# Tokens times fused weight as a 2x2 block product with seven products instead of eight

### What is the reference?

```python
def cond(x):                        # weight 1024x1024, adapter rank 16
    base = einsum('bsi,oi->bso', x, weight) + bias
    low = einsum('bsi,bri->bsr', x, lora_a_weights[adapter_id])
    delta = einsum('bsr,bor->bso', low, lora_b_weights[adapter_id])
    return base + scale[:, None, None] * delta
def ffn(x):                         # base_w 1024x1024, E, K, R = 8, 2, 16
    gate_logits = einsum('bsd,ed->bse', x, gate_w)
    weights, selected = top_k(gate_logits, 2)
    weights = softmax(weights, axis=2)
    result = einsum('bsd,od->bso', x, base_w) + base_b
    w_full = sum(one_hot(selected, 8) * weights[..., None], axis=2)
    low = einsum('bsd,erd->ebsr', x, lora_A)
    return result + 2.0 * einsum('ebsr,eor,bse->bso', low, lora_B, w_full)
out = x + ffn(cond(x))
```

### What was edited?

The 1160 columns of the fused weight are cut into 240 direct ones (experts' A, gate, 104 of the output) and two halves of 460 that a 2x2 block product covers: rows are the two token tiles of a batch row, the contraction is cut into two halves of 512, the columns into two halves of 460. Seven products (the form with four sums on either side) stand in for eight. One product is 12 matmuls of 460 columns (4 contraction tiles, 3 passes); the direct columns, with the adapter's 16, take 24 matmuls of 256 columns for each token tile. VectorE forms the four sums of token quadrants for each batch row and adds three products that are shared between outputs into the residual; ScalarE copies one of them out of PSUM. The four differences of weight quadrants are formed once from PSUM in stage A, so its row tiles come in the order 0, 4, 1, 5, ... and its blocks are 240, 460 and 460 wide. Two more things differ: the ninth row tile's stationary operand is stored in the order in which it is read (before, it was read with a stride of eight elements), and lbf, the experts' B, has a buffer of its own.

```diff
...
+HALF = 460
+DIRECT = W - 2 * HALF
+BLOCKS = [(0, DIRECT), (DIRECT, DIRECT + HALF), (DIRECT + HALF, W)]
+GD = R + DIRECT
 LORA = slice(R, R + ER)
 GATE = slice(R + ER, R + EG)
+OUTS = [(0, DIRECT - EG), (DIRECT - EG, DIRECT - EG + HALF), (DIRECT - EG + HALF, D)]
...
+B11, B21, B22, T1, T2, T3, T4 = range(7)
+A11, A12, A21, A22, S2, S3, S4 = range(7)
+S1 = A21
...
+D_BANK = (3, 4)
+BANK_A, BANK_D, BANK_C, BANK_B = 5, 0, 1, 2
...
+def row_tile_of(n):
+    return n // 2 + HT * (n % 2)
+def block_at(n, q):
+    return (0, 2, 1)[q] if n % 2 and n < KT else q
...
+        raw_a11, raw_a12 = (x_raw[0][:, n, :] for n in range(2))
+        raw_a21, raw_a22 = (x_raw[1][:, n, :] for n in range(2))
+        raw_s1, raw_s3, raw_s2, raw_s4 = raw_a22, raw_a21, raw_a11, raw_a12
+        QUADRANTS = [(A11, raw_a11), (A12, raw_a12), (A21, raw_a21), (A22, raw_a22)]
...
+        lora_b_raw = wc_raw[:].rearrange("p (c k) -> p k c", k=KT)
+        def lora_b_parts(part):
+            return wc_hl[0][:, part, :].rearrange("p (k c) -> p k c", k=KT)
...
+            for n in range(KT):
+                if n < 2:
+                    row_tile_high(n)
+                evacuate_high(n)
+                if 2 <= n < KT - 2:
+                    row_tile_high(n)
+                if n == KT - 2:
+                    act.wait_ge(s_wcr, 16 * (KT - 1))
+                    split_high(act, lora_b_parts(HI), lora_b_raw).then_inc(s_chi, 1)
+                if n in (1, 3):
+                    for kind in (T1, T3, T2, T4):
+                        difference_high(kind, n // 2)
...
+            def batch(b, first=False, last=False):
+                token_stack_high(b, 0)
+                sum_high(b, S3, raw_s3, 2)
+                sum_high(b, S2, raw_s2, 3)
+                stack_copy(b, 0)
+                token_stack_high(b, 1)
+                sum_high(b, S4, raw_s4, 4)
+                sum_high(b, S1, raw_s1, 4)
+                stack_copy(b, 1)
+                act.wait_ge(s_prod, PRODS * b + 1)
+                act.activation(u1[:], half_sums(BANK_A), ACT.Copy).then_inc(s_u1, 1)
+                gate_exp(b, 0)
+                gate_exp(b, 1)
+                weighted_high(b, 0)
+                weighted_high(b, 1)
+                if first:
+                    act.wait_ge(s_lbr, 16)
+                    split_high(act, lbf_hl[:, HI, :], lbf_raw[:]).then_inc(s_lbh, 1)
+                if not last:
+                    for n, (kind, raw) in enumerate(QUADRANTS):
+                        if n % 2 == 0:
+                            act.wait_ge(s_x[n // 2], 16 * b + 32)
+                        act.wait_ge(s_prod, PRODS * b + (1, 5, 5, 6)[n])
+                        x_quadrant_high(kind, raw)
...
+            def evacuate_low(n):
+                odd, mt = n % 2, row_tile_of(n)
+                j = mt % HT
+                before = 5 * (n // 2) + 2 * odd
+                direct, direct_high = gd[:, LO, mt, R:GD], gd[:, HI, mt, R:GD]
+                dve.wait_ge(s_ghi, before + 1)
+                split_low(dve, direct, block_sums(odd, 0), direct_high).then_inc(s_free, 1)
+                if not odd:
+                    dve.wait_ge(s_ghi, before + 2)
+                    split_low(dve, operand(B11, j, LO), block_sums(odd, 1), operand(B11, j, HI)).then_inc(s_free, 1)
+                    dve.wait_ge(s_raw, 2 * j + 2)
+                    dve.tensor_tensor(t_buffer(T1, j), block_sums(odd, 2), t_buffer(T1, j), ALU.subtract).then_inc(s_free, 1)
+                    return
+                dve.wait_ge(s_ghi, before + 2)
+                dve.tensor_tensor(t_buffer(T3, j), block_sums(odd, 2), t_buffer(T3, j), ALU.subtract).then_inc(s_tf, 1)
+                dve.wait_ge(s_free, 2 * NB * j + 3)
+                dve.tensor_tensor(t_buffer(T2, j), block_sums(odd, 2), t_buffer(T1, j), ALU.subtract).then_inc(s_tf, 1)
+                split_low(dve, operand(B22, j, LO), block_sums(odd, 2), operand(B22, j, HI)).then_inc(s_free, 1)
+                dve.wait_ge(s_ghi, before + 3)
+                dve.wait_ge(s_tf, 3 * j + 2)
+                dve.tensor_tensor(t_buffer(T4, j), block_sums(odd, 1), t_buffer(T2, j), ALU.subtract).then_inc(s_tf, 1)
+                split_low(dve, operand(B21, j, LO), block_sums(odd, 1), operand(B21, j, HI)).then_inc(s_free, 1)
+            def difference_low(kind, j, high):
+                dve.wait_ge(s_th, high)
+                split_low(dve, operand(kind, j, LO), t_buffer(kind, j), operand(kind, j, HI)).then_inc(s_tl, 1)
+            for n in range(KT):
+                if n < 2:
+                    row_tile_low(n)
+                evacuate_low(n)
+                if 2 <= n <= KT - 2:
+                    row_tile_low(n)
+                if n in (1, 3):
+                    for i, kind in enumerate((T1, T3, T2, T4)):
+                        difference_low(kind, n // 2, 4 * (n // 2) + i + 1)
+                if n == 1:
                     dve.wait_ge(s_biases, 32)
+                if 1 <= n <= 6:
+                    for k in {1: (0, 1), 6: (6, 7)}.get(n, (n,)):
+                        bias_terms(k)
...
+            x_low(0, 0, *QUADRANTS[0])
+            x_low(0, 1, *QUADRANTS[1])
             p_low(0)
             p_low(1)
+            for b in range(NB):
+                bias_low(b)
+            for i, kind in enumerate((T2, T3, T1, T4)):
+                for j in (2, 3):
+                    difference_low(kind, j, 4 * 2 + 2 * i + j - 1)
             p_low(2)
+            for n in range(2, 4):
+                x_low(0, n, *QUADRANTS[n])
...
+            def batch(b, first=False, last=False):
+                dve.wait_ge(s_xlo, XPARTS * b + 4)
+                dve.tensor_tensor(raw_s1, raw_a21, raw_a22, ALU.add).then_inc(s_sf, 1)
+                dve.wait_ge(s_sf, SUMS * b + 1)
+                dve.tensor_tensor(raw_s3, raw_a11, raw_a21, ALU.subtract).then_inc(s_sf, 1)
+                dve.wait_ge(s_sf, SUMS * b + 2)
+                dve.tensor_tensor(raw_s2, raw_s1, raw_a11, ALU.subtract).then_inc(s_sf, 1)
+                dve.wait_ge(s_sf, SUMS * b + 3)
+                dve.tensor_tensor(raw_s4, raw_a12, raw_s2, ALU.subtract).then_inc(s_sf, 1)
+                token_stack_low(b, 0)
+                x_low(b, 4, S3, raw_s3)
+                x_low(b, 5, S2, raw_s2)
+                token_stack_low(b, 1)
+                x_low(b, 6, S4, raw_s4)
+                x_low(b, 7, S1, raw_s1)
+                routing(b, 0)
+                routing(b, 1)
+                dve.wait_ge(s_u1, b + 1)
+                for h in range(2):
+                    dve.wait_ge(s_o[h], 16 * b + 16)
+                dve.tensor_tensor(o[1][2], o[1][2], u1[:], ALU.add).then_inc(s_acc, 1)
+                dve.wait_ge(s_prod, PRODS * b + 2)
+                dve.tensor_tensor(u2[:], half_sums(BANK_B), u1[:], ALU.add).then_inc(s_acc, 1)
+                dve.wait_ge(s_prod, PRODS * b + 3)
+                dve.wait_ge(s_acc, 6 * b + 1)
+                dve.tensor_tensor(o[1][2], half_sums(BANK_C), o[1][2], ALU.add).then_inc(s_acc, 1)
+                weighted_low(b, 0)
+                dve.wait_ge(s_acc, 6 * b + 2)
+                dve.tensor_tensor(o[0][2], o[0][2], u2[:], ALU.add).then_inc(s_acc, 1)
+                dve.tensor_tensor(o[1][1], o[1][1], u2[:], ALU.add).then_inc(s_acc, 1)
+                dve.wait_ge(s_prod, PRODS * b + 4)
+                dve.wait_ge(s_acc, 6 * b + 3)
+                dve.tensor_tensor(o[1][2], half_sums(BANK_D), o[1][2], ALU.add).then_inc(s_acc, 1)
+                weighted_low(b, 1)
+                if first:
+                    dve.wait_ge(s_lbh, 1)
+                    split_low(dve, lbf_hl[:, LO, :], lbf_raw[:], lbf_hl[:, HI, :]).then_inc(s_lbl, 1)
+                if not last:
+                    for n, (kind, raw) in enumerate(QUADRANTS):
+                        x_low(b + 1, n, kind, raw)
+                dve.wait_ge(s_acc, 6 * b + 6)
+                finals = [(o[0][0], ps[D_BANK[0]][:, R + EG:GD]), (o[1][0], ps[D_BANK[1]][:, R + EG:GD]),
+                          (o[0][1], half_sums(BANK_A)), (o[0][2], half_sums(BANK_D)),
+                          (o[1][1], half_sums(BANK_C)), (o[1][2], half_sums(BANK_B))]
+                for n, (slot, sums) in enumerate(finals):
+                    dve.wait_ge(s_out, FINALS * b + n + 1)
+                    dve.tensor_tensor(slot, sums, slot, ALU.add).then_inc(s_free, 1)
...
-            row_tile(KT, 0, lambda a, k: wc_hl[0][:, a, k:D:KT], after_block)
+            row_tile(KT, 0, (0, 1, 2), after_block)
...
+            def direct(b, h, kinds, between=()):
                 for k in range(KT):
+                    if k % HT == 0:
+                        pe.wait_ge(s_xlo, XPARTS * b + {A11: 1, A12: 2, A21: 3, A22: 4}[kinds[k // HT]])
                     for n, (a, m) in enumerate(PASSES):
+                        stationary = tokens(kinds[k // HT], a)[:, k % HT * P:(k % HT + 1) * P]
```

(224 more changed lines are left out.)

423 lines of the change are left out of this document (172 added, 251 removed).

### What does the profiler show before the change?

One profiled execution on the slowest core, in us unless ns is written; L12 is line 12 of the kernel. 1 busy time (PEld: TensorE's weight loads), 2 busy tenths in 40 slices (PEclk: granted clock), 3 DMA queues, 4 the chain that ended last, 5 costly groups with the idle time before them and its releaser, 6 DMA issues.

```text
span 371.6 us, 5757 instructions
## 1 busy us (share of the span) xinstructions
PE 362.7 (98%) x2030; PEld 360.9 (97%) x2030; DVE 164.9 (44%) x474; ACT 67.6 (18%) x151; POOL 18.4 (5%) x37
## 2 busy tenths in 40 slices
PE   5899999999999999999999999999999999999996
PEld 5899999999999999999999999999999999999996
DVE  2996955234514243343433533444335343453333
ACT  3755122212222201021011010210101101101010
POOL 1001050000040000000000000000000000000000
PEclk9999999999999999999999999999999999999999
DMA  7761341041103060423413324144042242331311
GB/s 219 249 215 56 92 134 61 0 169 56 41 16 115 0 196 14 174 81 108 169 58 135 105 88 169 56 137 148 21 183 82 98 169 80 113 134 59 115 56 56
DMA packets 15773, 39.31 MB, mean 106 GB/s; under 512 B 2067, under 2 KB 7315, under 8 KB 15764
## 3 DMA queue, kind: packets, MB, share of 16 engines
q1 hardware_dynamic: 15764, 39.20, 30.7%
HBM read 29.39 MB, written 10.10 MB: 106 GB/s over the span
## 4 chain that ended last, share of the span: by engine, by line
PE 96%; DMA 2%; SPq 1%; DVE 1%; ACT 0%; issue 0%
PE ps L652 56%; PE ps L613 25%; PE ps L602 6%; PE ps L674 6%; PE ps L668 2%; DMA wf_raw<-wf 2%; PE ps L692 0%; SPq L205 0%; DVE o_sb L570 0%; PE ps L629 0%; PE ps L683 0%; SPq L200 0%; DVE wf_hl L188 0%; DVE wc_hl L188 0%; ACT wc_hl L185 0%
## 5 line engine op out<-in xcount | busy, mean ns | idle before, releaser
L652 PE MATMUL ps<-g,x 128*128 128x384 f32 (+1 forms) x1152 | 219.7, 343 | 0.0
L652 PEld LDWEIGHTS ps<-g,x 128*128 128x128 f32 x1152 | 204.6, 188 | 1.1
L613 PE MATMUL ps<-wf_hl,wc_hl 128*128 128x388 f32 (+1 forms) x504 | 94.2, 348 | 0.0
L613 PEld LDWEIGHTS ps<-wf_hl,wc_hl 128*128 128x128 f32 x504 | 94.0, 210 | 0.0
L188 DVE TENSOR_TENSOR lw_hl<-ps,lw_hl 128x128 fp32r<-128x128 f32 x16 | 4.7, 292 | 65.8 <-ACT lw_hl L185 65.8
L602 PE MATMUL ps<-wf_hl,wc_hl 128*128 128x388 f32 (+1 forms) x144 | 27.5, 354 | 5.8 <-ACT wf_hl L185 4.4
L602 PEld LDWEIGHTS ps<-wf_hl,wc_hl 128*128 128x128 f32 x144 | 26.9, 199 | 6.1 <-ACT wf_hl L185 4.4
L441 DVE SCALAR_TENSOR_TENSOR bsum<-wf_hl,bc,bsum 128x388 f32<-128x388 f32 (+1 forms) x48 | 27.7, 623 | 1.0 <-DVE bsum L441 0.9
L188 DVE TENSOR_TENSOR g<-ps,g 128x388 f32 (+3 forms) x24 | 12.8, 555 | 32.1 <-ACT g L185 32.1
L570 DVE TENSOR_TENSOR o_sb<-ps,o_sb 128x384 f32<-128x384 f32 (+1 forms) x48 | 24.1, 513 | 2.2 <-PE ps L674 1.0
L674 PE MATMUL ps<-wc_hl,lw_hl 128*128 128x384 f32 (+1 forms) x144 | 25.0, 318 | 0.0
(11 more groups left out here) (50 smaller groups left out, 132.6 us busy)
## 6 DMA issues: line engine op xcount, KB each, us to landing
x_raw<-xT SPq DMA_DIRECT2D x16, 512.0 KB, 4.2
o_sb<-xr SPq DMA_DIRECT2D x16, 512.0 KB, 3.3
out<-o_sb SPq DMA_DIRECT2D x14, 512.0 KB, 2.7
wf_raw<-wf SPq DMA_DIRECT2D x7, 580.0 KB, 5.4
wc_raw<-wc SPq DMA_DIRECT2D x6, 512.0 KB, 3.3
c_st<-p_dram SPq DMA_DIRECT2D x21, 72.5 KB, 2.2
p_dram<-p_hl SPq DMA_DIRECT2D x2, 580.0 KB, 4.4
wf_raw<-wc SPq DMA_DIRECT2D x8, 128.0 KB, 3.9
```

Source lines behind the costliest of these rows:

```text
L613: ins = pe.matmul(out_block(odd, b), stationary(a, k), wf_moving[b][:, m, k, :], start=(k == 0 and n == 0), stop=(k == KT - 1 and n == 2))
L652: ins = pe.matmul(sums(h, b), x[h][:, a, k, :], g[:, m, k, lo:hi], start=(k == 0 and n == 0), stop=False, skip_group_check=True)
```

### What were the times without the change?

| | |
|---|---|
| time, median of 3 runs | 373.19 us (372.54 to 373.3) |
| profiled execution, span | 371.6 us |
| PE busy | 362.7 us (98%) |
| PEld (weight loads, overlap PE) | 360.9 us (97%) |
| DVE / ACT / POOL busy | 164.9 (44%) / 67.6 (18%) / 18.4 us (5%) |
| granted TensorE clock | 1.00 of full speed in every slice |
| chain that ended last | PE 96%, DMA 2%, SP queue 1%, DVE 1% |

### What was expected?

The prediction took TensorE to bound both stages. From 373.2 us it took 19.6 (stage B) and 4.7 (strided row tile), added 1.3 (blocks) and 2 (wait), giving 352.2; it said 353 us, range 347 to 360.

### Did it help?

The edit saved 5.1% of the run time.

| | before | after |
|---|---|---|
| time, median of four executions | 373.20 us (372.54 to 373.3) | 353.91 us (353.01 to 354.98) |
| ratio | | 0.9489, 95% interval 0.9471 to 0.9507 |
| profiled execution, span | 371.6 us | 351.3 us |

Faster by 19.3 us, 5.1%. Two of the four executions after took 353.01 and 353.05 us, at a mean granted clock of 1.000 and 0.998, and two took 354.78 and 354.98, at 0.993 and 0.995, so the median of 353.91 lies between two groups. The trace kept is of the execution of 353.05 us.

A forecast was written before the change was run, and what follows sets the result against it.

The forecast's parts named there:

- TensorE bounds the kernel, and VectorE's new work does not hold it up: Both stages: TensorE never idles in 32 us of stage B; VectorE later has some 22 us of work in 27.6, no wait.
- The feared case: Stage B: VectorE's chain holds TensorE up by 3 us or more every batch row, giving about 377 us; slower had 0.04.
- The price of a matmul by its columns: TensorE: cost goes with columns, no weight-load floor at 256; 212 ns for 460 columns, 116 for 256, 50 for 104.
- Stage B: A batch row goes from 30.05 us to 27.6 us; eight batch rows save 19.6 us.
- The strided ninth row tile: Stage A: 242 ns a matmul when read with a stride, 177 in the other tiles; contiguous it saves 4.7 us.
- The blocks of stage A: Stage A: blocks of 240, 460, 460 cost 12.8 us a tile against 12.7, 1.3 us in all.
- The wait at the start of stage B: TensorE waits about 2 us while VectorE's differences, second tile's split and four sums stand ahead of the first adapter stack.
- The total: Whole kernel: the terms summed to 352.2 us and 353 was said; faster had a chance of 0.95.

### Why was the prediction right, and the step in which it missed?

**The main cause.** The kernel is faster because TensorE, which bounds it, has 12 matmuls of 460 columns fewer for each of eight batch rows. With the changed kernel's column blocks and its ordered ninth row tile, but eight ordinary products, a batch row took 30.40 us; with seven it takes 27.89. The difference, 2.51 us, is 12 x 209 ns, and eight times that is 20.1 us. The timed difference between these two kernels is 17.6 us (371.55 against 353.91), because the changed kernel alone has a wait of 2.0 us at the start of stage B, and because two of its four executions ran some 1.8 us longer at a lower granted clock. With that wait taken away, by a change in VectorE's order in the first batch row, the seven products took 351.35 us, 20.2 under the eight.

**The whole change in three steps, each timed:** the ninth row tile's weights stored in reading order, alone, -4.5 us (372.98 to 368.49); the column blocks that the product form needs, +3.1 us (to 371.55); seven products in place of eight, -17.6 us (to 353.91, which was timed in another session beside its own 373.20). The separate buffer for lbf was not timed by itself; the kernel before has no wait of TensorE in stage B for it to remove.

**TensorE bounds the kernel, and VectorE's new work does not hold it up: right.** VectorE works 20.8 us of each 27.9 us batch row (12.2 of 30.1 before), close to the 22 us that were forecast, and TensorE does not wait for it in any batch row after the first: it is busy 27.89 of 27.89 us. The feared case, a wait in every batch row, did not come: the sums, the routing and the product additions are each done before the product that needs them, as TensorE's waits show.

**The price of a matmul by its columns: right for the wide ones, wrong for 104 columns. This is the step whose mechanism failed; the others that missed did so in size.** The prediction read 113 ns at 256 columns, saw no floor there and went on down the line to 50 ns for 104. In the changed kernel they cost about 109 ns. Extra matmuls with contiguous weights, put into the changed kernel, showed the shape: 111 ns at 104 columns, 144 at 320, 173 at 384, 207 at 460. By these, at the full clock, a matmul of this kind costs the larger of its weight load, about 111 ns, and its columns, about 0.45 ns each; the two meet near 250 columns, just under the 256 of the expert products that the prediction read, so those could not show the floor. Six products of 104 columns in a batch row at 59 ns more are 0.35 us, 2.8 us in eight. The Trainium skill, "TensorE: Matmul & The Clock Gate", section "LDWEIGHTS (loading the stationary operand)", lets a load's time go by its columns over 1.2: an estimate of 107 ns for 128 of them. The measured 111 ns is close to that.

**Stage B: forecast 19.6 us, measured 8 x 2.17 = 17.4.** The forecast of 27.6 us a batch row was 0.3 short of 27.89. By the starts in one batch row (152.32 to 180.21 us), the expert products took 3.16 us instead of 2.85, the 48 direct matmuls 5.75 instead of 5.6, the 84 of the products 17.7 instead of 17.8, and the stack products and transposes 1.3, as forecast.

**The strided ninth row tile: right.** The prediction put its weights, read with a stride of eight elements, down as 4.7 us of loss; stored in reading order, with nothing else changed, the kernel was 4.5 us faster, and the tile's matmuls fell from 242 to 177 ns. Why the stride cost so much the prediction did not say. With weights at a stride of eight elements a matmul took 238 ns at 64 columns and 243 at 460, so the load sets the price and the columns hide behind it. At 256 columns a stride of two cost nothing (119 ns), a stride of four nearly all (231). The Trainium skill, "SBUF — State Buffer", section "Door 1: The DMA port swizzle", tells of lines of 16 bytes, of which two accesses should hit each for full bandwidth; for f32 operands an estimate from that puts two accesses on a line at a stride of two elements and one at four, and the measured step lies between these two. The same note calls a stride of four f32 free; the 231 ns here differ from that, and the measurement decides.

**The blocks of stage A: forecast +1.3 us, measured nothing.** The prediction's own figures, 12.8 us a row tile against 12.7, give 0.9 in nine tiles and not 1.3. Six row tiles with blocks of 240, 460 and 460 took about 12.7 us each, as with 388, 388 and 384, which fits 24 matmuls at 112 ns and 48 at 208; the forecast for 460 columns was 212 ns. The same blocks in stage B, with eight products, cost 0.34 us a batch row, 2.7 us in eight, and that is most of the 3.1 us of the second step. The place is again the expert products with their 104 columns: nine of them, three of 104 columns and six of 460, took 1.59 us, where three of 256 and six of 384 had taken 1.39.

**The wait at the start of stage B: right.** Forecast about 2 us, measured 1.98. The cause was right too: VectorE did four token sums (2.9 us) ahead of the split that TensorE wanted. With that split alone moved ahead of the sums the wait was gone and the stage's first batch row was 2.0 us shorter.

**The total: close partly by luck.** The sum was 352.2 us, and 353 was said. Stage B was 2.2 us too hopeful and the blocks of stage A 1.3 us too gloomy. Another 1.0 us was gained ahead of stage B that the forecast did not count, 0.7 of it out of the first two row tiles. The end it did not count either: from the last matmul to the end of the span it took about 3.2 us before and 3.7 after, where the last expert products fill six outputs instead of three. These misses add up to 0.4 us and give 352.6. The two executions at the full clock took 353.0. The two at the lower clock lift the median by another 0.9; no trace of them exists, so where the clock fell in them is not known.

### What carries over to other kernels?

A product form that removes one multiplication in eight pays by what that multiplication cost on the bounding engine, here 2.51 us of 30.4 a batch row (8%, not 12.5%, since the direct columns and the small products are not reduced), provided that the engine of the sums has the slack and the sums stand in its queue behind what is needed sooner. Price a narrow matmul by its weight load and not by its columns: here, with fp32r weights of 128 columns and the full clock, 104 columns cost 111 ns and 256 only 119. Look at how the stationary operand is read before anything more ingenious: one strided operand, in one of nine row tiles, was worth 4.5 us, against 14.5 us (17.6 - 3.1) for the seven products with their blocks.

### What did the runs show of the hardware that was not expected?

TensorE's clock fell behind a run of narrow matmuls, though TensorE was busy the whole time by the profile. In the kernel with the extra matmuls the granted clock, 1.00 (2.4 GHz) until then, fell to 0.50 (1.2 GHz) at about 126.5 us, after 3.9 us of matmuls of 64, 104 and 128 columns spaced 111 ns apart, and came back at about 133.3 us. It fell a second time, for 3.4 us from about 150.4 us on, behind the group of 64 columns at a stride of eight and among the 256 columns at that stride. That the narrow matmuls are the cause is not shown: no run changed them alone. Busy time of PEld in a stretch of each fall, columns as above:

```profile
126.60:132.54 5.94, 5.94 (x29) 0.50 0.85 230
...
150.72:153.61 2.89, 2.89 (x13) 0.50 0.00 0
```

In the first, about 28 matmuls of 128 and then 192 columns with contiguous weights took 5.94 us, some 212 ns each whatever the width: nearly twice the 111 ns at the full clock. In the second, 12 matmuls of 256 columns with weights at a stride of eight took 2.89 us, 241 ns each, and at the full clock 64 and 460 columns at that stride cost 238 and 243. So the price of a contiguous weight load goes with TensorE's clock, and that of a strided one does not: half the clock cost it nothing. In stage B of the changed kernel, where 18 expert products hold only six narrow ones, it stayed at 1.00.

The strided price is a step, not a slope: at 256 columns 119 ns at a stride of two elements and 231 at four; at eight about 240, whatever the width. What the load itself costs at a stride of two is not shown below these 119 ns, as the columns would hide it.
